# Row scores of two heads in two 64-row tiles of the array, in an attention and expert kernel

### Which function is being tuned?

```python
x = L0_attn_x                                    # [4, 512, 128]
mod = (_silu(L0_c) @ L0_wmod).reshape(4, 6, 1, -1)
h = _layernorm(x) * (1 + ca) + sa
x = x + ga * attn(h)                             # 16 heads of 8, causal
h = _layernorm(x) * (1 + cb) + sb
# top 2 of 4 experts per batch item; an expert:
scores = jnp.einsum('bhqd,bhkd->bhqk', q, k) / scale
o = jnp.einsum('bhqk,bhkd->bhqd', jax.nn.softmax(scores), v)
x1 = _layernorm(x + o @ ow.T + ob, n1w, n1b)
return _layernorm(x1 + relu(x1 @ l1w.T + l1b) @ l2w.T + l2b, n2w, n2b)
```

### What was edited?

The row scores contract over 64 rows, the first eight of the nine products; the ninth (least part times least part) stays in the key scores only. Heads go in pairs: the even head on the array's rows 0 to 63, the odd head on rows 64 to 127, from copies (`qodd`, `kodd`) that lie on the upper partitions and are loaded by two more DMAs per stack. The least product has scratch tensors and loads of its own. The order within a tick changes, and both members of a pair take their banks at once.

```diff
+PAIRS = PARTS * PARTS - 1
+KTILE = PAIRS * HD
-TENSOR_ORDER = (("T0",), ("T1", "S0", "S1", "T2", "P"), ("S2",), ("T3", "S3"))
+TENSOR_ORDER = (("T0",), ("T1", "T2", "S0", "P"), ("S2",), ("T3",))
...
-                        self.users.append(("S", (b.u + 1) * NJ * TICKS + NJ * (tick - 8) + int(op[1])))
+                        n = (b.u + 1) * NJ * TICKS + NJ * (tick - 8) + int(op[1])
+                        self.users += [("S", n), ("S", n + 1)]
...
+        kodd = sb("kodd", [P, 2, NJ // 2, S], BF16)
+        qodd = sb("qodd", [P, 2, NJ // 2, S], BF16)
...
             def load_stack(v, g):
 
                 wait(sp, st_full, (v - 1) * NJ * TICKS + NJ * T * (g + 1))
-                wait(sp, s_full, (v - 1) * NJ * TICKS + NJ * T * (g + 1))
+                wait(sp, s_full, v * NJ * TICKS + NJ * T * (g - 1))
...
-                for dst, src in ((qstk, q_rows), (kstk, k_rows)):
-                    sp.dma_start(dst[0:KROWS, NJ * g:NJ * g + NJ, :], src[v % 2, g // 2, g % 2]).then_inc(stk_in[g], DMA)
+                heads, at = slice(NJ * g, NJ * g + NJ), (v % 2, g // 2, g % 2)
+                sp.dma_start(qstk[0:KTILE, heads, :], rows_of(q_dram)[at]).then_inc(stk_in[g], DMA)
+                sp.dma_start(kstk[0:KTILE, heads, :], rows_of(k_dram)[at]).then_inc(stk_in[g], DMA)
+                if v > 0 or g > 0:
+                    sp.dma_start(qodd[KTILE:P, g % 2, :, :], odd_of(q_dram)[(*at, 1)]).then_inc(stk_in[g], DMA)
+                    sp.dma_start(kodd[KTILE:P, g % 2, :, :], odd_of(k_dram)[(*at, 1)]).then_inc(stk_in[g], DMA)
+                sp.dma_start(qstk[KTILE:KROWS, heads, :], least_of(q_least)[at]).then_inc(least_in[g], DMA)
+                sp.dma_start(kstk[KTILE:KROWS, heads, :], least_of(k_least)[at]).then_inc(least_in[g], DMA)
...
+            def store_part(name, w, rows, i, parts, done):
+
+                n = rows.stop - rows.start
+                last = PARTS - 1
+                if name == "q":
+                    dst, least = q_dram[w, rows, i:PAIRS:PARTS, :], q_least[w, rows, :]
+                else:
+                    dst, least = k_dram[w, rows, i * PARTS:min(i * PARTS + PARTS, PAIRS), :], k_least[w, rows, :]
+                copies = PARTS if i < last else PARTS - 1
+                sp.dma_start(dst, parts[rows, i, :].unsqueeze(1).to_broadcast([n, copies, S])).then_inc(done, DMA)
+                if i == last:
+                    sp.dma_start(least, parts[rows, i, :]).then_inc(done, DMA)
...
-            def score_tile(b, tick, c):
+            def score_pair(b, tick, c):
...
+                h = NJ * g + c
                 wait_for_bank(("S", n))
-                nc.tensor.matmul(dst[:, 0:keys], qstk[0:KROWS, h, t * P:(t + 1) * P], kstk[0:KROWS, h, 0:keys],
-                                 start=True, stop=True).then_inc(s_full, 1)
+                wait_for_bank(("S", n + 1))
+                nc.tensor.matmul(even, qstk[0:KTILE, h, cols], kstk[0:KTILE, h, 0:keys], start=True, stop=True,
+                                 tile_position=(0, 0)).then_inc(s_full, 1)
+                nc.tensor.matmul(odd, qodd[KTILE:P, g % 2, c // 2, cols], kodd[KTILE:P, g % 2, c // 2, 0:keys],
+                                 start=True, stop=True, tile_position=(KTILE, 0)).then_inc(s_full, 1)
```

More of the change, by code:

```diff
@@ L336, in bank_tokens @@
             return bank(b, name).rearrange("p (t d) -> p t d", t=T)
-        scratch = [2, P, PARTS, PARTS, S]
-        q_dram = nc.dram_tensor("q_scratch", scratch, BF16).ap()
-        k_dram = nc.dram_tensor("k_scratch", scratch, BF16).ap()
+        q_dram = nc.dram_tensor("q_scratch", [2, P, PAIRS, S], BF16).ap()
+        k_dram = nc.dram_tensor("k_scratch", [2, P, PAIRS, S], BF16).ap()
+        q_least = nc.dram_tensor("q_least", [2, P, S], BF16).ap()
+        k_least = nc.dram_tensor("k_least", [2, P, S], BF16).ap()
         mod_dram = nc.dram_tensor("mod_scratch", [NB, 6 * D], F32).ap()
@@ L351, in tokens, with rows_of, odd_of, least_of @@
             return a.rearrange("(t p) d -> p t d", p=P)
-        q_rows = q_dram.rearrange("w (gp j sub d) a i n -> w gp sub (d a i) j n", gp=2, j=NJ, sub=2)
-        k_rows = k_dram.rearrange("w (gp j sub d) a i n -> w gp sub (d a i) j n", gp=2, j=NJ, sub=2)
+        def rows_of(dram):
+            return dram.rearrange("w (gp j sub d) c n -> w gp sub (d c) j n", gp=2, j=NJ, sub=2)
+        def odd_of(dram):
+            return dram.rearrange("w (gp jp jo sub d) c n -> w gp sub jo (d c) jp n", gp=2, jp=NJ // 2, jo=2, sub=2)
+        def least_of(dram):
+            return dram.rearrange("w (gp j sub d) n -> w gp sub d j n", gp=2, j=NJ, sub=2)
         consts_in = sem("consts_in")
@@ L396, in adaln_kernel @@
         stk_in = [sem(f"stk{g}_in") for g in range(NQ)]
+        least_in = [sem(f"least{g}_in") for g in range(NQ)]
         vpad_ready = sem("vpad_ready")
@@ L429, in adaln_kernel, with stk_after, least_after @@
         b_out = sem("b_out")
-        LOADS = {"qa": 2, "a_out": 3, "const": 5, "scr": 2 * PARTS}
+        LOADS = {"qa": 2, "a_out": 3, "const": 5, "scr": 2 * (PARTS + 1)}
+        def stk_after(v, g):
+            return ((v + 1) * 4 - (2 if g == 0 else 0)) * DMA
+        def least_after(v):
+            return (v + 1) * 2 * DMA
         def pb_after(w):
@@ L505, in load_stack, with store_parts @@
                     sp.wait_ge(scr_out, (v + 1) * LOADS["scr"] * DMA)
-                for dst, src in ((qstk, q_rows), (kstk, k_rows)):
-                    sp.dma_start(dst[0:KROWS, NJ * g:NJ * g + NJ, :], src[v % 2, g // 2, g % 2]).then_inc(stk_in[g], DMA)
-            def store_parts(b, name, dram, parts):
+                heads, at = slice(NJ * g, NJ * g + NJ), (v % 2, g // 2, g % 2)
[17 more added lines that the diff above has]
+                    sp.dma_start(least, parts[rows, i, :]).then_inc(done, DMA)
+            def store_parts(b, name, parts):
                 v = b.u + 2
                 for g in range(NQ):
-                    wait(sp, stk_in[g], (v - 1) * 2 * DMA)
+                    if v > 1:
+                        sp.wait_ge(stk_in[g], stk_after(v - 2, g))
+                        sp.wait_ge(least_in[g], least_after(v - 2))
                 for i in range(PARTS):
@@ L518, in store_parts @@
                         sp.wait_ge((part_ready if i == 1 else split)[name], v + 1)
-                    dst = dram[v % 2, :, :, i, :] if name == "q" else dram[v % 2, :, i, :, :]
-                    sp.dma_start(dst, parts[:, i, :].unsqueeze(1).to_broadcast([P, PARTS, S])).then_inc(scr_out, DMA)
+                    store_part(name, v % 2, slice(0, P), i, parts, scr_out)
             def store_first_parts(gp):
@@ L525, in store_first_parts @@
                 for i in range(PARTS):
-                    for name, dram, parts in (("q", q_dram, q_parts), ("k", k_dram, k_parts)):
+                    for name, parts in (("q", q_parts), ("k", k_parts)):
                         if gp == 0:
@@ L531, in store_first_parts @@
                                 sp.wait_ge((part_ready if i == 1 else split)[name], 1)
-                        dst = dram[0, half, :, i, :] if name == "q" else dram[0, half, i, :, :]
-                        sp.dma_start(dst, parts[half, i, :].unsqueeze(1).to_broadcast([P // 2, PARTS, S]))\
-                          .then_inc(first_out if gp == 0 else scr_out, DMA)
+                        store_part(name, 0, half, i, parts, first_out if gp == 0 else scr_out)
             def item(b, name):
@@ L576, in item @@
                 elif name == "scrq":
-                    store_parts(b, "q", q_dram, q_parts)
+                    store_parts(b, "q", q_parts)
                 elif name == "scrk":
-                    store_parts(b, "k", k_dram, k_parts)
+                    store_parts(b, "k", k_parts)
                 elif name == "loadPA":
@@ L986, in score_tile @@
                 n = (b.u + 1) * NJ * TICKS + NJ * (tick - 8) + c
+                keys = (t + 1) * P if knd == "A" else S
+                cols = slice(t * P, (t + 1) * P)
+                even, odd = shared[:, use.bank(("S", n)), 0:keys], shared[:, use.bank(("S", n + 1)), 0:keys]
                 if v == 0 and g == 0:
@@ L989, in score_tile @@
                         pe.wait_ge(first_made, 2)
[L990 to L993, removed]
-                wait_for_bank(("S", n))
[L995 to L999, removed]
-                                     start=True, stop=True).then_inc(s_full, 1)
-                    return
-                nc.tensor.matmul(dst[:, 0:keys], qstk[0:KROWS, h, t * P:(t + 1) * P], kstk[0:KROWS, h, 0:keys],
-                                 start=True, stop=True).then_inc(s_full, 1)
+                    for p, dst in ((c, even), (c + 1, odd)):
+                        if t == 0:
+                            pe.wait_ge(heads_made, p + 1)
+                        wait_for_bank(("S", n + p - c))
+                        nc.tensor.matmul(dst, first_q[:, p, cols], first_k[:, 0:keys], start=True, stop=True).then_inc(s_full, 1)
```

(12 more changed lines are left out.)

### What does the profiler show before the change?

One profiled execution on the slowest core, in us unless ns is written; L12 is line 12 of the kernel. 1 busy time (PEld: TensorE's weight loads), 2 busy tenths in 40 slices (PEclk: granted clock), 3 DMA queues, 4 the chain that ended last, 5 costly groups with the idle time before them and its releaser, 6 DMA issues.

```text
span 713.5 us, 13034 instructions
## 1 busy us (share of the span) xinstructions
PE 670.9 (94%) x4218; PEld 289.4 (41%) x4218; DVE 525.2 (74%) x1444; ACT 457.4 (64%) x977; POOL 307.4 (43%) x675
## 2 busy tenths in 40 slices
PE   6889999899999999999999999999999999999995
PEld 3434454444543422434434334343443433433344
DVE  5666787868689888868777876886877787688025
ACT  2156757566566677685786677668578666666742
POOL 6444357063170360283273355428327344242444
PEclk9999999999999999999999999999999999999998
DMA  2772542925618218316413721621551352132010
GB/s 75 197 218 66 179 97 69 263 69 159 160 53 236 77 58 251 107 34 184 132 36 91 223 63 41 205 79 35 183 167 35 93 165 67 35 82 58 2 56 16
DMA packets 81788, 78.76 MB, mean 110 GB/s; under 512 B 6580, under 2 KB 78388, under 8 KB 81720
## 3 DMA queue, kind: packets, MB, share of 16 engines
q1 hardware_dynamic: 81618, 77.90, 38.3%
q10 hardware_dynamic: 102, 0.02, 0.0%
HBM read 44.81 MB, written 32.52 MB: 108 GB/s over the span
## 4 chain that ended last, share of the span: by engine, by line
PE 74%; DVE 8%; ACT 6%; DMA 4%; issue 3%; POOL 3%; SPq 2%; POOLq 0%; DVEq 0%; ACTq 0%
PE pv_ps L1046 21%; PE st_ps L1020 17%; PE shared L1002 17%; PE shared L1085 6%; PE shared L1096 4%; ACT probs L836 3%; DVE neg_max L1288 3%; PE shared L1089 3%; DMA qstk<-off_rows 2%; PE shared L1079 1%; PE shared L1073 1%; DMA k_scratch<-k_parts 1%; PE st_ps L1023 1%; ACT att_u L847 1%; DMA x_in<-in_x 1%
## 5 line engine op out<-in xcount | busy, mean ns | idle before, releaser
L836 ACT ACTIVATE probs<-st_ps 128x512 f32<-128x512 f32 (+3 forms) x768 | 372.8, 544 | 151.0 <-PE st_ps L1020 103.6
L1288 DVE TENSOR_REDUCE neg_max<-shared 128x1 f32<-128x512 f32 x512 | 327.0, 683 | 74.3 <-PE shared L1002 70.6
L1020 PE MATMUL st_ps<-qstk,kstk 75*128 75x512 bf16 (+3 forms) x768 | 257.1, 354 | 15.7 <-ACT probs L836 13.0
L1002 PE MATMUL shared<-kstk,qstk 72*128 72x512 bf16 (+3 forms) x752 | 239.4, 356 | 4.4 <-DMA kstk<-k_scratch 1.9
L1046 PE MATMUL pv_ps<-probs,vpad 128*32 128x512 f32 (+3 forms) x1536 | 185.0, 554 | 0.7 <-ACT probs L836 0.7
L1285 DVE CUSTOM_DVE_ANT_0 masked<-shared,mask_q 128x128 bf16<-128x128 f32 (+3 forms) x256 | 113.3, 486 | 39.0 <-PE shared L1002 36.9
L1002 PEld LDWEIGHTS shared<-kstk,qstk 72*128 72x128 bf16 x752 | 71.4, 98 | 164.9 <-DVE neg_max L1288 73.5
L1020 PEld LDWEIGHTS st_ps<-qstk,kstk 75*128 75x128 bf16 x768 | 74.4, 98 | 90.8 <-ACT probs L836 38.0
L668 POOL CAST max_cols<-neg_max 128x16 bf16<-128x16 f32 x48 | 9.4, 196 | 116.2 <-DVE neg_max L1288 74.9
L679 POOL TENSOR_SCALAR var_e<-mv 128x4 f32<-128x4 f32 x22 | 5.0, 227 | 120.6 <-DVE mv L1230 120.2
L1046 PEld LDWEIGHTS pv_ps<-probs,vpad 128*32 128x32 f32 x1536 | 30.2, 108 | 63.8 <-ACT probs L836 35.2
(11 more groups left out here) (183 smaller groups left out, 668.4 us busy)
## 6 DMA issues: line engine op xcount, KB each, us to landing
qstk<-q_scratch SPq DMA_DIRECT2D x48, 288.0 KB
kstk<-k_scratch SPq DMA_DIRECT2D x48, 288.0 KB
q_scratch<-q_parts SPq DMA_DIRECT2D x33, 384.0 KB, 3.4
k_scratch<-k_parts SPq DMA_DIRECT2D x33, 384.0 KB, 4.4
w_post<-in_w_exp SPq DMA_DIRECT2D x8, 579.5 KB, 5.1
rows_post<-in_rows_exp SPq DMA_DIRECT2D x8, 384.0 KB, 3.6
w_in<-in_w_exp SPq DMA_DIRECT2D x8, 193.0 KB, 4.4
q_scratch<-q_parts SPq DMA_DIRECT2D x6, 192.0 KB, 4.3
```

Of the source, the lines that this page charges most:

```text
L836: nc.scalar.activation(probs[:, tick % PBUF, slot, lo:S], st_ps[:, (NJ * tick + slot) % RING, lo:S], ACT.Exp, scale=SCALE).then_inc(exp_do ...
L1002: nc.tensor.matmul(dst[:, 0:keys], qstk[0:KROWS, h, t * P:(t + 1) * P], kstk[0:KROWS, h, 0:keys], start=True, stop=True).then_inc(s_full, 1)
L1020: ins = nc.tensor.matmul(st_ps[:, i % RING, lo:S], kstk[0:KALL, h, key * P:(key + 1) * P], qstk[0:KALL, h, lo:S], start=True, stop=(b.step ...
L1288: ins = v.tensor_reduce(found, scores, AX.X, ALU.max, negate=True)
```

### How long did it take before?

| what | value |
|---|---|
| time, median of 3 runs | 717.34 us (715.08 to 720.63) |
| profiled execution: own time, span | 715.32 us, 713.5 us |
| PE busy | 670.9 us (94%) x4218 |
| VectorE (DVE) busy | 525.2 us (74%) |
| ScalarE (ACT) busy | 457.4 us (64%) |
| DMA queue q1 | 77.90 MB, 38.3% of 16 engines |
| granted TensorE clock, mean | 0.995 |
| chain that ended last | PE 74%, DVE 8%, ACT 6%, DMA 4% |
| row scores on PE (L1002) | x752, 239.4 us busy, 4.4 us idle before |
| key scores on PE (L1020) | x768, 257.1 us busy, 15.7 us idle before |
| product with v on PE (L1046) | x1536, 185.0 us busy, 0.7 us idle before |

### Did it help?

Run time went up by 3.3%.

The changed kernel takes 741.63 us in the median (740.0 to 743.86, 4 runs) against 718.4 us of the kernel before in the same session: a ratio of 1.0329, 95% interval 1.0278 to 1.038. It is slower by some 3%, at the upper end of the predicted range of 694 to 742 us. The profiled execution took 740.0 us, with a span of 738.3 us.

The account below looks back on a forecast made before the run. TensorE was taken to bound the stretch where most row scores run (busy 98.53 of 100 us). Tiling about -14, waits +17 and A units +2 made +5 us, so 721 us, range 694 to 742.

Parts of the forecast that it names:

- A pair saves 0.38 us in two, three more changes of tiling cost 0.27, so 0.11 us per tick remain.: B units, each tick: two pairs streaming side by side save more than three added tiling changes cost, 14 us gained.
- T2 waits for the last exponential, some 0.35 us in 6 ticks of 16, 17 us in all.: B units, ticks without an item behind slots 3 and 0: T2 waits for T3's exponential, 17 us beside 13.0 before.
- In the A units the pairs save less than the changes cost, 2 or 3 us.: A units: rows are narrower, so pairs save less than the tiling changes cost, a loss of 2 or 3 us.
- The extra loads fit beside a DMA share of 0.36.: Added DMA loads: they fit beside a DMA share of 0.36; no time for them in the sum.

### Why the prediction went wrong

The main cause of the slowdown is the order within a tick, not the tiles. TensorE takes its instructions in order, and the third key score of a tick (T2) must wait until ScalarE has made the exponential of the last key score of the tick before (T3), which frees the bank of a ring of three that T2 writes. Before, three row scores of 0.22 us stood between T3 and T2, besides two key scores; the change put all three elsewhere. The new order alone, on the kernel before, took 760.67 us against 715.52, with the waits for exponentials at 40.5 us instead of 13.0. With that one key score moved behind the product with v, and pairs and loads of the change kept, the kernel took 718.87 us instead of 741.63 (ratios to the kernel before of 1.0038 and 1.0329).

The forecast was 721 us, a sum of +5 us, with 35% for faster and 37% for slower by over 1%; the kernel took 741.63 us, at the very end of the stated range of 694 to 742. Its terms one by one:

- *A pair saves 0.38 us in two, three more changes of tiling cost 0.27, so 0.11 us per tick remain.* The net was right, in part by luck. With the pairs put back on the whole array and all else of the change kept, a B unit of 16 ticks took 62.86 us against 60.83: 0.127 us per tick, 16 us over the eight units where 14 were forecast. A change of tiling took 0.10 us, forecast 0.09. But two pairs save about 0.44 us and not 0.38, since 0.22 of the 0.32 us from a pair to what follows is left when the change is taken off; and a tick has not three more changes but 2.2 (67 per unit against 32), since the second pair mostly follows the product directly. By these two, 0.22 us should remain; why only 0.127 shows in the unit's time was not taken apart. The Trainium skill, page "TensorEngine Tiling (Array Packing)", section "Tiling Modes", says that changing the mode of tiling drains TensorE and that different tiles work in parallel; the trace fits both (0.10 us per change; members of a pair starting within 0.01 us).
- *T2 waits for the last exponential, some 0.35 us in 6 ticks of 16, 17 us in all.* This is the step that failed: the mechanism was right, the size was not. The delay of one wait was nearly right: T2 starts 1.08 us after T3, forecast 1.0, and so 0.42 us late. The count was wrong. Waits were forecast only in ticks without an item behind slots 3 and 0 (another product put between T3 and T0 or T0 and T1), about 6 of 16, of B units alone; the trace shows 119 of them in the whole kernel where there were 35: 77 instead of 19 in the B units, 38 instead of 16 in the A units, 4 instead of none in the opening. The order alone cost 3.4 us per B unit (62.86 against 59.50), 27 us in eight, and the A units, which the term left out, 17 us more (178.8 against 161.6 us from the first copy of the product to the end of the A units). Not all of those 17 us are waits: the waits for exponentials grew there by some 8 us (14.6 against 6.4), and the granted clock was 0.80 in 150 to 200 us of that run, by an estimate from this share another 10 us. The whole was 45 us where 17 were forecast. An item does not always cover the wait: ScalarE evicts many of the items and does other work of its own, which pushes the awaited exponential back. In one such tick it began 0.79 us after T3 instead of 0.42, behind an eviction of 0.69 us, and T2 started 1.43 us after T3. How much of the 45 us is of this kind was not added up.
- *In the A units the pairs save less than the changes cost, 2 or 3 us.* Not borne out as a cost of the pairs. The A units lost 9.3 us, but with the pairs put back on the whole array they lost 13.4, so the pairs gained there too, if anything: spells of low clock differ between the two runs. With T2 moved the A units still lost 6.2 us. Of these, 2.6 us are longer waits for a row of maxima that is loaded behind the added stack loads (4.7 us against 2.1), and in the 25 us around the longest of them, of 3.1 us, the granted clock was 0.86.
- *The extra loads fit beside a DMA share of 0.36.* Right in the B units: with the new order and whole-array scores a unit took 62.86 us with and without them. In the A units they may be behind the longer waits just named, which no run without the loads shows. Wrong in the opening: a row score there waited 4.79 us for a copy where it had waited 1.93 for its stack, and the first copy of the product came 4.1 us later. The order alone, without the loads, brought 1.8 us of this.

The changed kernel's 24.8 us in the two profiled executions are thus 4.1 us of the opening, 9.3 us of the A units and 11.4 us of the B units, and of the latter the order took about 27 us and the tiling gave back about 16.

Even with T2 behind the product, where TensorE's waits for exponentials are nearly those of before (16.0 us against 13.7, the product's own among them), the pairs did not make the kernel faster: 718.87 us against 715.52, ratio 1.0038. The B units gained 7.2 us, the opening and the A units gave back 10.1. Whether the loads could be placed so that neither waits for them was not tried.

### What carries over to other kernels?

On an engine that works in order, whatever stands between a product and the next wait on its consumer is latency cover; before an instruction is moved or shortened, add up the starts from the producer to the wait and compare them with the round trip through the other engine. A chain of waits that names that engine only seldom does not say how thin the cover is: here it was 1.32 us for a round trip of 1.08, and taking 0.66 of it away took the waits from 35 to 119 over 192 ticks. When tiles of the array share a tick with whole-array products, count the changes of tiling from one instruction to the next, items included, and price them against what the tiles save.

### What did the runs show of the hardware?

- A change of tiling cost 0.10 us whether from the whole array to 64-row tiles, from those to 32-column tiles, or back to the whole array (0.32 us from pair to key score, from pair to product, and from key score to pair, where a score of 512 columns streams in 0.22). From the product straight to a pair it took 1.00 us, as from the product to a whole-array score. So a pair with one change costs 0.32 us against 0.44 us in series, not half.
- The idle time of TensorE in the profile understates a stall after a matmul: 0.26 us of idle time were a delay of 0.42 us between starts, since the tail of 0.16 us counts as busy.
- In the opening the granted clock fell in both kernels, behind waits of TensorE for loads: in 46 to 52 us its mean was 0.88 in the kernel before, with a wait of 1.93 us that ended at 41.06, and 0.59 in the changed kernel, with one of 4.79 us that ended at 45.41; in 52 to 58 us it was 1.00 in both. A key score of 512 columns was on record with 0.60 us right after the longer wait and with 0.38 us later.
